# Evacuating the gate broadcast on ScalarE, with doubled buffers, in a mixture-of-experts stage

## The diff under test

The gate copy moves from VectorE to ScalarE. Its PSUM tile is doubled (pcw0, pcw1), and its SBUF tile holds two experts, so that a broadcast waits for the copy two before it. The bf16 tile of w1 has two slots that alternate by step; w2 keeps one. No arithmetic changes.

```diff
-        with nc.sbuf_tensor(f"w1b_{th}", [128, WB * 8 * 1024], BF16) as w1b, \
-             nc.sbuf_tensor(f"w2b_{th}", [128, WB * 8 * 1024], BF16) as w2b, \
+        with nc.sbuf_tensor(f"w1b_{th}", [128, 2 * 8 * 1024], BF16) as w1b, \
+             nc.sbuf_tensor(f"w2b_{th}", [128, 8 * 1024], BF16) as w2b, \
...
-             nc.sbuf_tensor(f"cwb_{th}", [128, NTCH * CH], BF16) as cwb, \
+             nc.sbuf_tensor(f"cwb_{th}", [128, 2 * NTCH * CH], BF16) as cwb, \
...
-             nc.psum_tensor(f"pcw_{th}", [128, CH], F32) as pcw:
+             nc.psum_tensor(f"pcw0_{th}", [128, CH], F32) as pcw0, \
+             nc.psum_tensor(f"pcw1_{th}", [128, CH], F32) as pcw1:
...
                     cdeps = [dt_]
-                    if s >= WB:
-                        if isw1:
-                            cdeps.append(step_hgrp[(s - WB, 7, NTCH - 1)])
-                        else:
-                            cdeps.append(step_ygrp[(s - WB, 7, NTCH - 1)])
+                    if isw1:
+                        if s >= 2:
+                            cdeps.append(step_hgrp[(s - 2, 7, NTCH - 1)])
+                        ws = (s % 2) * 8
+                    else:
+                        if s >= 1:
+                            cdeps.append(step_ygrp[(s - 1, 7, NTCH - 1)])
+                        ws = 0
...
-                        if tch >= 1:
-                            deps.append(cwb_ev[(e, tch - 1)])
-                        if e >= 1:
-                            deps += [step_scale[(2 * e - 1, fm, tch)]
+                        if tch >= 2:
+                            deps.append(cwb_ev[(e, tch - 2)])
+                        if e >= 2:
+                            deps += [step_scale[(2 * e - 3, fm, tch)]
                                      for fm in range(8)]
-                            deps.append(cwb_ev[(e - 1, NTCH - 1)])
+                            deps.append(cwb_ev[(e - 2, NTCH - 1)])
                         bc = sch.op(
                             "tensor", lambda te, e=e, tch=tch, th=th:
-                            te.matmul(pcw[:],
+                            te.matmul(pcw[tch % 2][:],
...
                         cwb_ev[(e, tch)] = sch.op(
-                            "vector", lambda ve, tch=tch:
-                            ve.tensor_copy(out=cwb[:, tch * CH:(tch + 1) * CH],
-                                           in_=pcw[:]),
-                            deps=[bc], inc=env.s_dv)
+                            "scalar", lambda sc, e=e, tch=tch:
+                            sc.copy(out=cwb[:, ((e % 2) * NTCH + tch) * CH:
+                                            ((e % 2) * NTCH + tch + 1) * CH],
+                                    in_=pcw[tch % 2][:]),
+                            deps=[bc], inc=env.s_ac)
```

More of the change, by code:

```diff
@@ L835, in _moe_pass @@
             ps_y = [py0, py1]
+            pcw = [pcw0, pcw1]
             sch = Sched(nc)
@@ L877, in _moe_pass @@
                     cdeps = [dt_]
-                    if s >= WB:
-                        if isw1:
-                            cdeps.append(step_hgrp[(s - WB, 7, NTCH - 1)])
-                        else:
-                            cdeps.append(step_ygrp[(s - WB, 7, NTCH - 1)])
+                    if isw1:
[6 more added lines that the diff above has]
+                        ws = 0
                     dst = w1b if isw1 else w2b
-                    ws = (s % WB) * 8
                     ct = sch.op(
@@ L932, in _moe_pass @@
                                 ps_h[hidx % 2][:],
-                                env_w1b_slice(w1b, s, kd, fm, WB),
+                                env_w1b_slice(w1b, s, kd, fm, 2),
                                 x1h[:, kd * THL + tch * CH:
@@ L952, in _moe_pass @@
                         ptk = sch.op(
-                            "gpsimd", lambda gp, fm=fm, tch=tch:
+                            "gpsimd", lambda gp, fm=fm, tch=tch, e=e:
                             gp.tensor_mul(
@@ L958, in _moe_pass @@
                                         fm * THL + (tch + 1) * CH],
-                                in1=cwb[:, tch * CH:(tch + 1) * CH]),
+                                in1=cwb[:, ((e % 2) * NTCH + tch) * CH:
+                                        ((e % 2) * NTCH + tch + 1) * CH]),
                             deps=[stk, cwb_ev[(e, tch)]], inc=env.s_pl)
@@ L979, in _moe_pass @@
                                 ps_y[yidx % 2][:],
-                                env_w1b_slice(w2b, s, kf, ym, WB),
+                                env_w1b_slice(w2b, s, kf, ym, 1),
                                 hsb[:, kf * THL + tch * CH:
```

## The computation

```python
h = jax.nn.silu(jnp.einsum('td,edf->etf', flat, w1))   # w1: 8 x 1024 x 2048
y = jnp.einsum('etf,efd->etd', h, w2)                  # w2: 8 x 2048 x 1024
out = jnp.einsum('etd,te->td', y, cw)                  # cw: the gate, tokens x 8
```

## Baseline

| | us |
|---|---|
| measured time, median of 2 | 10006.45 (9997.61 to 10015.29) |
| profiled execution, its own time | 9627.52 |
| span of its slowest core | 9626.0 |
| TensorE matmuls busy | 7032.6 (73%) |
| VectorE busy | 2435.1 (25%) |
| ScalarE busy | 2097.1 (22%) |
| GpSimd busy | 1740.9 (18%) |

### Profiler output for the unedited kernel

One profiled execution on the slowest core, in us unless ns is written; L12 is line 12 of the kernel. 1 busy time (PEld: TensorE's weight loads), 2 busy tenths in 40 slices (PEclk: granted clock), 3 DMA queues, 4 the chain that ended last, 5 costly groups with the idle time before them and its releaser, 6 DMA issues. The chain is left out here.

```text
span 9626.0 us, 74090 instructions; the slowest of 8 cores (9537.7 to 9626.0 us)
## 1 busy us (share of the span) xinstructions
PE 7032.6 (73%) x23880; PEld 2296.3 (24%) x23880; DVE 2435.1 (25%) x3752; ACT 2097.1 (22%) x2513; POOL 1740.9 (18%) x2420
## 2 busy tenths in 40 slices
PE   4787867777787886444677788777848877778875
PEld 1111111111111111111233333333313333333331
DVE  2311121221112111344222222221242222222224
ACT  0343433333343443101111111111111111111111
POOL 1011111101111111011323223223112322322321
PEclk9655555555555555776888898898769988889987
DMA  3000000000000000221212211212121121121121
GB/s 101 2 3 3 3 3 3 3 2 3 3 3 2 3 3 20 85 73 53 92 44 62 70 50 56 70 41 65 57 101 53 53 70 44 62 70 59 47 66 70
DMA packets 131763, 402.36 MB, mean 42 GB/s; under 512 B 19128, under 2 KB 28472, under 8 KB 131392
## 3 DMA queue, kind: packets, MB, share of 16 engines
q1 hardware_dynamic: 113984, 347.28, 11.4%
q0 software_dynamic: 17408, 50.35, 1.5%
HBM read 347.23 MB, written 50.33 MB: 41 GB/s over the span
## 5 line engine op out<-in xcount | busy, mean ns | idle before, releaser
L931 PE MATMUL ph<-x1h,w1b 128*128 128x512 bf16 x8192 | 1869.2, 393 | 304.0 <-DVE w1b L887 303.9
L954 POOL TENSOR_TENSOR hsb<-hsb,cwb 128x512 bf16<-128x512 bf16 x1024 | 1190.9, 1163 | 3357.5 <-ACT hsb L946 3356.8
L978 PE MATMUL py<-hsb,w2b 128*128 128x512 bf16 x8192 | 1797.3, 383 | 0.0
L428 ACT ACTIVATE probT<-ps_s,bias 128x1024 bf16<-128x1024 f32 x1152 | 1272.1, 1115 | 1885.6 <-PE ps_s L418 1885.0
L946 ACT ACTIVATE hsb<-ph 128x512 bf16<-128x512 f32 x1024 | 612.5, 598 | 3826.3 <-PE ph L931 3806.3
L994 DVE TENSOR_TENSOR acc<-acc,py 128x512 f32<-128x512 f32 x1024 | 704.3, 688 | 2647.5 <-PE py L978 2647.5
L418 PE MATMUL ps_s<-qT,kTg 64*128 64x512 bf16 x2304 | 1164.8, 619 | 2.9 <-PEq L63 2.9
L931 PEld LDWEIGHTS ph<-x1h,w1b 128*128 128x128 bf16 x8192 | 821.7, 101 | 1350.6 <-issue 488.0
L978 PEld LDWEIGHTS py<-hsb,w2b 128*128 128x128 bf16 x8192 | 807.2, 99 | 984.9 <-issue 78.7
L500 DVE RECIPROCAL recipS<-ps_c 1x512 f32<-1x512 f32 x128 | 429.1, 3352 | 2299.7 <-PE ps_c L481 2299.7
L481 PE MATMUL ps_c<-probT,vaug 128*65 128x512 bf16 x1792 | 948.7, 632 | 58.6 <-ACT probT L428 58.6
(11 more groups left out here) (145 smaller groups left out, 2368.6 us busy)
## 6 DMA issues: line engine op xcount, KB each, us to landing
stgw<-w SPq DMA_DIRECT2D x512, 512.0 KB, 4.3
xstg<-xT SPq DMA_DIRECT2D x32, 512.0 KB, 4.5
xst<-xT SPq DMA_DIRECT2D x64, 256.0 KB, 5.5
x1f<-resid POOLq DMA_DIRECT2D x64, 256.0 KB, 2.4
xst<-x1f SPq DMA_DIRECT2D x64, 256.0 KB, 5.2
outT<-outf POOLq DMA_DIRECT2D x64, 256.0 KB, 2.3
ctxh<-ctxs POOLq DMA_DIRECT2D x128, 64.0 KB, 2.0
ctxr<-ctxh SPq DMA_DIRECT2D x64, 128.0 KB, 4.0
```

Source lines behind the costliest of these rows:

```text
L428: sc.activation(out=probT[:, (pr % 3) * PW:(pr % 3 + 1) * PW], in_=ps_s[pr % 2][:], func=AF.Exp, scale=0.125, bias=bias4[:, hh:hh + 1]),
L931: [te.matmul(ps_h[hidx % 2][:], env_w1b_slice(w1b, s, kd, fm, WB), x1h[:, kd * THL + tch * CH: kd * THL + (tch + 1) * CH], start=(kd == 0) ...
L954: gp.tensor_mul(out=hsb[:, fm * THL + tch * CH: fm * THL + (tch + 1) * CH], in0=hsb[:, fm * THL + tch * CH: fm * THL + (tch + 1) * CH], in ...
L978: [te.matmul(ps_y[yidx % 2][:], env_w1b_slice(w2b, s, kf, ym, WB), hsb[:, kf * THL + tch * CH: kf * THL + (tch + 1) * CH], start=(kf == 0) ...
```

## On the chip

The kernel now needs 3.7% less time.

The changed kernel takes 0.9633 times the time of the kernel before (95% interval 0.9599 to 0.9668), 9264 us against 9617 us as means of the compared executions: 353 us less. In some executions of either kernel the cores of one die are granted a lower clock and take some per cent longer; to judge by their times the two behind the 10006.45 us of the table were of that kind, the profiled one (9627.52 us) was not, and the comparisons leave such executions out.

The account below looks back on a forecast made before the run. TensorE was taken to bound the expert stage. Removing 696.7 us of waits and 34.4 us of broadcasts and adding 304 us saves 427 us; 10006 less 427, rounded up a little, gives 9585 us, range 9535 to 9690.

Parts of the forecast that it names:

- the direction: Whole kernel: faster by over 2%, chance 0.93; within 2%, 0.06; slower, 0.01.
- the cause: Even-step starts: TensorE waits for the gate copy, which stands on VectorE behind all 16 casts; longest wait 39.46 us.
- the base: Measured time of the kernel before, 10006 us, from which the forecast subtracted 427 us.
- the saving: Expert stage: 696.7 us of waits and 34.4 us of broadcasts go, 304 us of waits appear; 427 us in sum.
- even steps became like odd ones: Step starts: with copies on ScalarE, an even step waits only for the w1 casts, 19.0 us, like an odd one.
- the w2 casts fit under phase h: Phase h: w2 casts finish some 20 us into its 58.32 us, so phase y shouldn't wait.
- the second slot of w1: w1 staging: brings nothing by itself, as the casts still stand behind the adds of the step before on VectorE.
- the 379 us between the profiled and the measured time: Whole kernel: measured time lies 379 us above the profiled one, which the profile doesn't explain.
- a danger that a busier TensorE would be granted the lower clock for longer: TensorE clock: half or all of the gain is returned, ending at 9830 to 10006 us; no separate chance given.
- the 731 us that were to go: Even-step starts: 696.7 us of waits for the gate copy and 34.4 us of broadcasts disappear.
- the wait for w1 that replaces them: Starts of 16 even steps: a wait for the w1 casts appears, 16 x 19.0 = 304 us.

## Looking back

### Why the direction and the cause were right and the time was wrong

A step has phase h (the matmuls with w1) and phase y (those with w2). Its start is the time from the end of phase y of the step before to its first matmul of phase h; means of starts leave out the first step of each pass.

**The main cause.** The copy of the gate broadcast stood on VectorE behind 16 weight casts, 8 of which (w2) the next matmuls did not need. VectorE works in program order, so TensorE waited for 8 needless casts at the start of each of the 16 even steps. Moving the copies to ScalarE, with no other change, took the start of these steps from 42.8 to 19.3 us in the mean of the cores, and the time to 0.9593 of the kernel before (0.9466 to 0.9720); the full change gave 0.9633 (0.9599 to 0.9668). With the copies left on VectorE, and only placed ahead of the w2 casts, the start was 22.7 us and the ratio 0.9673 (0.9513 to 0.9833).

The Trainium skill, page "PSUM — Partial Sum Buffer", section "Engine vs sequencer instructions", says that the queues of ScalarE, VectorE and GpSimd are strictly first in, first out. The traces agree: before, the first broadcast was done at 5468.9 us and its copy ran at 5507.54 us, though VectorE sat idle for 2.00 us before the last cast alone (timeline of the kernel before: start us, us, instruction):

```profile
5468.53 0.38 PE L905 MATMUL pcw<-cwT,sel8e 8*128 8x512 bf16 x1
...
5507.54 0.68 DVE L913 CAST cwb<-pcw 128x512 bf16<-128x512 f32 x1
```

**Right: even steps became like odd ones.** The forecast was that an even step would start like an odd one, with the broadcasts inside the wait for w1. The starts are now 19.6 us (even) and 19.5 us (odd) on the slowest core.

**Right: the w2 casts fit under phase h.** The forecast had them end some 20 us into it. In an even step of the changed kernel they ended 22.7 us into a phase h of 58.14 us, 35 us before phase y. TensorE's idle time before phase y is 0.0 us over the whole run, as before.

**Right: the second slot of w1 brings nothing.** With single tiles and the copies on ScalarE, TensorE's waits at the starts of all steps came to 639.0 us, against 641.0 us with the doubled tiles; with the doubled tiles and the copies back on VectorE the kernel took 0.9925 of the time before (0.9871 to 0.9978). The casts stand behind the adds of the step before in either.

**Wrong: the time, by the base that the saving was taken from.** The forecast was 10006 less 427, rounded up to 9585 us, with a range of 9535 to 9690; the changed kernel took 9264 us. The step that failed is the base, the median of the only two timed executions at hand. The kernel before took 9617 us in the executions compared with it, and its own profiled execution had shown 9627.52 us. The forecast saw the 379 us between the profiled and the measured time, called them unexplained, and priced them only as a danger that a busier TensorE would be granted the lower clock for longer. (The price was off too: half of the 427 us given back would have been about 9793 us, not 9830, and still over 2% faster than 10006.) That danger didn't come: matmuls of both phases kept their means of 393 and 383 ns, and the mean granted clock of the slowest core rose from 0.724 to 0.731. From 9617 the same saving would have given 9190 us, 74 us below what was measured.

**Too large: the saving, by 74 us of 427.** Measured are 9617 - 9264 = 353 us. Of the terms, the 731 us that were to go (waits for the copy and broadcasts on even steps) were right: on the slowest core the 16 starts add up to 729 us (14 x 43.2 + 63.9 + 60.7, with the first step of each pass counted from its first broadcast). The mis-sized term is the wait for w1 that replaces them, 16 x 19.0 = 304 us, which measured 353 us (14 x 19.6 + 36.8 + 41.6). Some 40 us of these 49 belong to the first step of each pass, which was priced like the others. There is nothing staged ahead: in the first pass the first w1 cast began at 4595.5 us, 17.5 us after the first broadcast, where in a later step two casts run at once. Another 8 us are the odd steps, 19.5 instead of 19.0 us, where the forecast had the staging unchanged. This gives 427 - 49 - 8 = 370 us. The span of the slowest core fell by 359.5 us: the 731 us were 2 us too many, its phases h and y took 3.3 us more in all (3670.0 against 3666.7 us), it reached the first broadcast 2.0 us later, and it took 3.1 us more after the last phase y. The mean of the timed executions fell by 353 us, some 6 us less than this one span; single executions of the changed kernel that were compared lie between 9212 and 9299 us.

**What stays open.** Odd steps start 0.8 us later than before in the mean of the cores, with the copies on ScalarE, and stay within 0.2 us of before with the copies on VectorE. Over 16 steps it is 13 us. On the slowest core, VectorE's w1 casts of the odd steps waited 208.6 us in all for their transfers, against 200.3 us before (467.1 and 440.1 us over all steps): the 8 us there are weights that land later. Why they do is not shown. Starting the w1 casts before the adds of the step before, which could give the second slot a use, wasn't tried either.

### What to carry to other kernels

When an engine waits for a short instruction on an engine that is 75% idle, look at what stands ahead of that instruction in the other engine's order: here a copy of 0.69 us held TensorE up for 39.5 us, some 20 us more than the w1 casts that had to be waited for anyway, because it was issued behind casts that only a later phase needed. Moving it ahead in the order (0.9673 of the time before) or to an engine that was idle then (0.9593) gave nearly the same; more buffers alone gave little (0.9925). And before a saving is subtracted, set the measured time against the profiled execution's own: where they are 4% apart, the base is as uncertain as that, and the range must reach from both.

### What the runs showed of the hardware

**An idle time of 19 us cost TensorE as much clock as one of 43 us.** In the waits the mean granted clock was 0.57 (40 us, kernel before) and 0.58 (18 us, changed kernel), where 1.2 GHz is 0.50, and the first 6 us of phase h ran at 0.52 and 0.56 before the clock was 1.00 (stretch, length, busy us of TensorE, weight load, VectorE, ScalarE and GpSimd, then the granted clock, DMA share, GB/s; kernel before, then changed kernel):

```profile
5468.00:5508.00 40.00, 0.91 (x4) 0.19 (x2) 11.99 (x18) 0.00 (x0) 0.00 (x0) 0.57 0.61 196
5512.00:5518.00 6.00, 6.00 (x15) 2.07 (x16) 0.69 (x1) 0.60 (x1) 1.15 (x1) 0.52 0.00 0
5520.00:5570.00 50.00, 50.00 (x233) 22.70 (x232) 0.00 (x0) 17.34 (x29) 33.34 (x30) 1.00 0.01 1
...
5419.00:5437.00 18.00, 0.63 (x3) 0.23 (x3) 4.75 (x7) 1.07 (x3) 0.00 (x0) 0.58 0.59 180
5437.00:5443.00 6.00, 6.00 (x17) 2.13 (x16) 1.39 (x2) 0.60 (x1) 1.17 (x1) 0.56 0.73 244
```

These two phases h took 58.32 and 58.14 us, against 55.42 us for phase y, which has as many matmuls and no wait before it. In the mean of all cores, without the longer phases of the next item, phase h of the kernel before took 57.7 us on even steps (start 42.8 us) and 57.5 us on odd ones (18.6 us); in the changed kernel it took 57.6 us on both. So halving the wait gave nothing back on the clock, and the matmul mean stayed at 393 ns.

**Some stretches run at 0.81 of the full clock, in both kernels.** Phase y took 67.39 us instead of 55.42 us in two of the 32 steps of the slowest core, before and after. Busy time by stretch, of the kernel before (columns as above):

```profile
6567.00:6622.00 55.00, 55.00 (x256) 24.81 (x254) 21.33 (x31) 0.60 (x1) 1.37 (x2) 1.00 0.00 1
6732.00:6799.00 67.00, 67.00 (x256) 27.63 (x254) 21.33 (x31) 0.60 (x1) 1.15 (x1) 0.81 0.00 0
```

and of the changed kernel:

```profile
5080.00:5147.00 67.00, 67.00 (x257) 27.63 (x254) 21.34 (x31) 0.60 (x1) 1.15 (x1) 0.81 0.00 1
5230.00:5285.00 55.00, 55.00 (x256) 24.95 (x255) 21.33 (x31) 0.60 (x1) 1.68 (x2) 1.00 0.00 1
```

The same phase of 256 matmuls is in each (one more is counted where a window cuts into the neighbouring phase). The mean of 0.81 lies between the two levels of 1.2 and 2.4 GHz (0.50 and 1.00), nearer the upper; it does not tell by itself whether the clock alternated. As both kernels have two such phases y on that core, and its phases h and y differ by 3.3 us in all, the comparison of their traces is hardly touched. The cores of a die did not share these stretches: in the profiled execution of the kernel before only cores 0 and 1 had them, in that of the changed kernel cores 0, 1, 4 and 5, while every phase y of the other cores took 55.42 us.

**The w2 casts got slower where they overlap GpSimd's multiply, at no cost to phase y.** Their mean rose from 794 to 970 ns, while the w1 casts, which run before the step's first multiply, stayed at 692 ns; GpSimd's multiply went from 1163 to 1169 ns. The Trainium skill, page "SBUF — State Buffer", section "SBUF: two separate sides", says that VectorE, in a mode that uses two ports or with two inputs in SBUF, and GpSimd contend for a shared pair of ports, which whichever starts first holds for its whole instruction while the other is blocked. The lengths agree with that (the longest w2 cast took 1.69 us, a cast of 0.69 and most of a multiply of 1.15 us); no run here shows the port, or the mode of the casts.
